# A GNN kernel: the gated stage also stores the rectified rows, and the feed-forward stage loads their finished sum

**Profiler page.** The page is one execution under the profiler, slowest core; times in us unless marked ns, Lnnn a source line. Parts: engine busy times, 40 slices in busy tenths (PEclk is TensorE's granted clock), DMA queues, the critical chain, the costliest instruction groups (busy, mean ns, idle before and its releaser), DMA issues. The chain is left out here.

```text
span 5675.6 us, 70401 instructions
## 1 busy us (share of the span) xinstructions
PE 3041.4 (54%) x13524; PEld 2066.9 (36%) x13524; DVE 2962.3 (52%) x12405; ACT 2758.6 (49%) x6914; POOL 3974.4 (70%) x3434
## 2 busy tenths in 40 slices
PE   1222221002555544999987888886888884222256
PEld 0111111001333333444444455443555553222245
DVE  3444444995333332888883333333999994010056
ACT  4555554993111111777763333334777773111168
POOL 4777775886777775777776888885555555777722
PEclk8555555555676666999998999998999997555589
DMA  7334334664343343333323444443222222333378
GB/s 260 87 88 88 88 88 95 223 224 127 89 89 86 87 90 70 106 110 112 107 87 102 95 96 93 93 94 74 96 96 98 98 98 57 60 59 60 56 245 308
DMA packets 390642, 621.81 MB, mean 110 GB/s; under 512 B 90280, under 2 KB 193900, under 8 KB 388912
## 3 DMA queue, kind: packets, MB, share of 16 engines
q0 software_dynamic: 188160, 247.73, 20.5%
q1 hardware_dynamic: 195096, 339.60, 18.8%
q10 hardware_dynamic: 7320, 33.78, 1.5%
HBM read 361.02 MB, written 259.84 MB: 109 GB/s over the span
## 5 line engine op out<-in xcount | busy, mean ns | idle before, releaser
L249 POOL DMA_INDIRECT agg<-msg_out,msg_target x392 | 629.0, 1605 | 158.1 <-issue 114.6
L225 PE MATMUL att_sums<-att_val,att_same 128*128 128x130 f32 x784 | 184.1, 428 | 750.2 <-ACT att_val L419 397.1
L225 PE MATMUL msg_p_sum<-msg_msg,msg_same 128*128 128x128 f32 x1568 | 294.3, 364 | 455.4 <-DVE msg_msg L743 455.3
L269 POOL DMA_INDIRECT msg_x_src<-x,msg_idx x392 | 399.3, 1019 | 149.3 <-issue 118.3
L269 POOL DMA_INDIRECT msg_x_dst<-x,msg_idx x392 | 387.6, 989 | 119.5 <-issue 118.9
L225 PEld LDWEIGHTS msg_p_sum<-msg_msg,msg_same 128*128 128x128 f32 x1568 | 271.3, 269 | 534.6 <-DVE msg_msg L743 275.4
L225 PEld LDWEIGHTS att_sums<-att_val,att_same 128*128 128x128 f32 x784 | 171.5, 331 | 762.5 <-issue 762.5
L225 PE MATMUL conv_sums<-conv_val,conv_same 128*128 128x128 f32 x784 | 181.4, 425 | 472.1 <-ACT conv_val L1507 235.8
L1426 PE MATMUL ff_p_o<-fw,ff_hid 128*128 128x128 f32 x2352 | 344.6, 314 | 124.2 <-DVE ff_hid L1338 124.2
L1338 DVE SCALAR_TENSOR_TENSOR ff_hid<-ff_pre 128x512 f32<-128x512 f32 x294 | 396.8, 1403 | 0.1
L1426 PEld LDWEIGHTS ff_p_o<-fw,ff_hid 128*128 128x128 f32 x2352 | 326.3, 225 | 146.9 <-DVE ff_hid L1338 104.7
(11 more groups left out here) (184 smaller groups left out, 10818.8 us busy)
## 6 DMA issues: line engine op xcount, KB each, us to landing
agg<-zero SPq DMA_DIRECT2D x147, 512.0 KB, 4.5
x<-gru_x POOLq DMA_DIRECT2D x98, 264.0 KB, 2.5
ff_x<-x SPq DMA_DIRECT2D x98, 264.0 KB, 2.7
x<-ff_x POOLq DMA_DIRECT2D x98, 262.0 KB, 2.5
nconv_x<-x SPq DMA_DIRECT2D x98, 262.0 KB, 4.8
natt_agg<-agg SPq DMA_DIRECT2D x98, 260.0 KB, 2.8
x<-natt_x POOLq DMA_DIRECT2D x98, 260.0 KB, 2.8
gru_x<-x SPq DMA_DIRECT2D x98, 260.0 KB, 2.7
```

The lines of the kernel that those rows point to most:

```text
L225: product = nc.tensor.matmul(sums[:, j, 0:columns], K.same[:, s, i, (j - first) * P:(j - first + 1) * P], rows[:, s, i, :], start=(i == fi ...
L249: pool.indirect_dma_start(table[:, :], bass.IndirectOffsetOnAxis(ap=K.target[:, s, j:j + 1], axis=0), out[:, s, j, :], None, compute_op=AL ...
L269: pool.indirect_dma_start(rows[:, s, j, :], None, source[:, :], bass.IndirectOffsetOnAxis(ap=K.idx[:, s, at + j:at + j + 1], axis=0)).then ...
```

**Timings so far.**

| what | value |
| --- | --- |
| time, median of 3 | 5686.26 us (5678.77 to 5691.72) |
| span of the profiled execution | 5675.6 us |
| busy, share of the span: PE / DVE / ACT / POOL | 54% / 52% / 49% / 70% |
| gated stage, from the first to the last tanh | 2258.9 to 2960.8 us |
| feed-forward stage, from the first to the last chunk of the leak | 3942.9 to 4735.4 us |

**Computes.**

```python
h = relu(layernorm(x));  x = x + L1(h, ...)      # messages, summed by target, then a gated update of the nodes
h = relu(layernorm(x));  x = x + L2(h, ...)      # messages, summed by target, then a feed-forward of the nodes

def L2(x, ...):                                  # x here is h
    x_  = layer_norm(x, ln1_g, ln1_b)
    m   = leaky_relu(concat([x_[dst], x_[src], dist]) @ conv_w1 + conv_b1) @ conv_w2 + conv_b2
    agg = segment_sum(m, dst)
    x   = x + agg                                # y in the kernel
    x_  = layer_norm(x, ln2_g, ln2_b)
    return x + leaky_relu(x_ @ ff_w1 + ff_b1) @ ff_w2 + ff_b2
```

**Patch.** The gated stage now also stores h (its tile h2) into the table agg[1], so the first message stage no longer clears that table and the message sums of the next stage are added onto h. The feed-forward stage loads y from there. ScalarE's rebuild of h and GpSimd's two adds that used it go; GpSimd keeps one add (x + bias row, into biased), and VectorE takes one more (biased + y, into rest). The moments of both layer norms come from one instruction for two rows, which reads them interleaved so that its even and odd halves are the two rows, and need no combining instruction behind it.

```diff
+def pair_stats(nc, stats, rows):
+
+
+    for i in range(T // 2):
+        last = nc.vector.bn_stats(stats[:, i, :], rows[:, 2 * i:2 * i + 2, :].rearrange("p t d -> p d t"))
+    return last
+
+
+def by_row(stats):
+
+    return stats.rearrange("p i (e c) -> p (i e) c", c=3)
...
-                sp.dma_start(block_of(clears, g), c["zero"][:, 0:clears.shape[2]]).then_inc(cleared, 16)
+                if clears is not None:
+                    sp.dma_start(block_of(clears, g), c["zero"][:, 0:clears.shape[2]]).then_inc(cleared, 16)
             sweep(sp, groups, step)
-            sp.wait_ge(cleared, 16 * groups)
+            if clears is not None:
...
-def nodes_gated(nc, c, x1_v, agg_v, x2_v, groups):
+def nodes_gated(nc, c, x1_v, agg_v, x2_v, y_v, groups):
...
-    h2 = sc.sb("h2", [P, 2, T, D])
+    h2 = sc.sb("h2", [P, RING, T, D])
...
                 pool.wait_ge(x2_ready, g + 1)
                 pool.dma_start(block_of(x2_v, g), x2[:, s, :, :].rearrange("p t d -> p (t d)")).then_inc(x2_out[s], 16)
+                pool.wait_ge(h2_ready, g + 1)
+                pool.dma_start(block_of(y_v, g), h2[:, s, :, :].rearrange("p t d -> p (t d)")).then_inc(h2_out[s], 16)
...
             def again(g, s):
                 dve.wait_ge(h2_ready, g + 1)
                 for j in range(T):
-                    last = nc.vector.bn_stats(stats_b[:, s % 2, j, :], h2[:, s % 2, j, :])
+                    last = nc.vector.bn_stats(stats_b[:, s % 2, j, :], h2[:, s, j, :])
...
-            def rectify(g, s):
+            def rectify(g, k, s):
                 act.wait_ge(off_ready, g + 1)
-                if past(g, 2):
-                    act.wait_ge(stats_b_ready, g - 1)
-                for j in range(T):
-                    last = nc.scalar.activation(h2[:, s % 2, j, :], x2[:, s, j, 0:D], ACT.Relu,
+                if past(g, RING):
+                    act.wait_ge(h2_out[s], 16 * k)
+                for j in range(T):
+                    last = nc.scalar.activation(h2[:, s, j, :], x2[:, s, j, 0:D], ACT.Relu,
                                                 scale=x2[:, s, j, D:D + 1], bias=x2[:, s, j, D + 1:D + 2])
                 last.then_inc(h2_ready, 1)
...
-def nodes_feedforward(nc, c, x2_v, agg_v, x3_v, groups, isq_all):
+def nodes_feedforward(nc, c, x2_v, y_v, x3_v, groups, isq_all):
     sc = Scope(nc, "ff")
     x = sc.sb("x", [P, RING, T, X2])
-    agg = sc.sb("agg", [P, RING, T, D])
-    h = sc.sb("h", [P, 2, T, D])
     y = sc.sb("y", [P, RING, T, D])
-    stats = sc.sb("stats", [P, 2, T, 6])
-    mom = sc.sb("mom", [P, 2, T, 2])
-    stats3 = sc.sb("stats3", [P, 2, T, 6])
-    mom3 = sc.sb("mom3", [P, 2, T, 2])
+    stats = sc.sb("stats", [P, 2, T // 2, 6])
+    stats3 = sc.sb("stats3", [P, 2, T // 2, 6])
...
-    rest = sc.sb("rest", [P, 2, T, D])
-    rest_b = sc.sb("rest_b", [P, RING, T, D])
+    biased = sc.sb("biased", [P, RING, T, D])
+    rest = sc.sb("rest", [P, RING, T, D])
...
+                    sp.wait_ge(biased_ready, g - RING + 1)
                     sp.wait_ge(rest_ready, g - RING + 1)
-                    sp.wait_ge(h_ready, g - RING + 1)
-                    sp.wait_ge(y_ready, g - RING + 1)
+                    sp.wait_ge(u_ready, g - RING + 1)
                     sp.sem_inc(sc.ticks, 1)
+                sp.dma_start(y[:, s, :, :].rearrange("p t d -> p (t d)"), block_of(y_v, g)).then_inc(y_in[s], 16)
                 sp.dma_start(x[:, s, :, :].rearrange("p t d -> p (t d)"), block_of(x2_v, g)).then_inc(x_in[s], 16)
-                sp.dma_start(agg[:, s, :, :].rearrange("p t d -> p (t d)"), block_of(agg_v, g)).then_inc(agg_in[s], 16)
...
-            def sums(g, k, s):
-                pool.wait_ge(h_ready, g + 1)
-                pool.wait_ge(agg_in[s], 16 * (k + 1))
+            def bias(g, k, s):
+                pool.wait_ge(x_in[s], 16 * (k + 1))
                 if past(g, RING):
-                    pool.wait_ge(u_ready, g - RING + 1)
-                nc.gpsimd.tensor_tensor(y[:, s, :, :], h[:, s % 2, :, :], agg[:, s, :, :],
-                                        ALU.add).then_inc(y_ready, 1)
-
-            def rests(g, s):
-                if past(g, 2):
-                    pool.wait_ge(rest_b_ready, g - 1)
-                pool.wait_ge(y_ready, g + 1)
-                nc.gpsimd.tensor_tensor(rest[:, s % 2, :, :], x[:, s, :, 0:D], y[:, s, :, :],
-                                        ALU.add).then_inc(rest_ready, 1)
-                pool.wait_ge(rest_ready, g + 1)
-                if past(g, RING):
-                    pool.wait_ge(sum_ready, g - RING + 1)
-                nc.gpsimd.tensor_tensor(rest_b[:, s, :, :], rest[:, s % 2, :, :], c["fb2_row"][:, :, :],
-                                        ALU.add).then_inc(rest_b_ready, 1)
-
-            def step(g, k, s):
-                if ahead(g, groups, 1):
-                    rests(g + 1, (s + 1) % RING)
-                if ahead(g, groups, 3):
-                    sums(g + 3, *after(k, s, 3))
+                    pool.wait_ge(rest_ready, g - RING + 1)
+                nc.gpsimd.tensor_tensor(biased[:, s, :, :], x[:, s, :, 0:D], c["fb2_row"][:, :, :],
+                                        ALU.add).then_inc(biased_ready, 1)
+
+            def step(g, k, s):
+                if ahead(g, groups, 2):
+                    bias(g + 2, *after(k, s, 2))
                 if past(g, 3):
                     store(g - 3, (s - 3) % RING)
-            sums(0, 0, 0)
-            rests(0, 0)
-            sums(1, 0, 1)
-            sums(2, 0, 2)
-            sweep(pool, groups, step, RING, 3)
+            bias(0, 0, 0)
+            bias(1, 0, 1)
+            sweep(pool, groups, step, RING, 2)
...
-                dve.wait_ge(rest_b_ready, g + 1)
+                dve.wait_ge(rest_ready, g + 1)
                 if past(g, RING):
                     dve.wait_ge(x3_out[s], 16 * k)
-                nc.vector.tensor_tensor(x3[:, s, :, 0:D], p_o[s % 2][:, :, :], rest_b[:, s, :, :],
+                nc.vector.tensor_tensor(x3[:, s, :, 0:D], p_o[s % 2][:, :, :], rest[:, s, :, :],
                                         ALU.add).then_inc(sum_ready, 1)
                 nc.vector.tensor_scalar(x3[:, s, :, D], isq_all[:, bass.ds(T * g, T)], 0.0, None,
                                         ALU.add).then_inc(isq_ready, 1)
                 dve.wait_ge(sum_ready, g + 1)
-                for j in range(T):
-                    last = nc.vector.bn_stats(stats3[:, s % 2, j, :], x3[:, s, j, 0:D])
-                last.then_inc(stats3_ready, 1)
-                dve.wait_ge(stats3_ready, g + 1)
-                dve.sem_inc(sc.ticks, 1)
-                for j in range(T):
-                    last = nc.vector.bn_aggr(mom3[:, s % 2, j, :], stats3[:, s % 2, j, :])
-                last.then_inc(mom3_ready, 1)
+                pair_stats(nc, stats3[:, s % 2, :, :], x3[:, s, :, 0:D]).then_inc(stats3_ready, 1)
...
-                nc.vector.scalar_tensor_tensor(x3[:, s, :, D + 2], mom3[:, s % 2, :, 0], -1.0, x3[:, s, :, D + 1],
-                                               ALU.mult, ALU.mult).then_inc(x3_ready, 1)
-
-            def moments(g, s):
-                dve.wait_ge(y_ready, g + 1)
-                for j in range(T):
-                    last = nc.vector.bn_stats(stats[:, s % 2, j, :], y[:, s, j, :])
-                last.then_inc(stats_ready, 1)
-                dve.wait_ge(stats_ready, g + 1)
-                dve.sem_inc(sc.ticks, 1)
-                for j in range(T):
-                    last = nc.vector.bn_aggr(mom[:, s % 2, j, :], stats[:, s % 2, j, :])
-                last.then_inc(mom_ready, 1)
+                nc.vector.scalar_tensor_tensor(x3[:, s, :, D + 2], by_row(stats3[:, s % 2, :, :])[:, :, 1], -1.0,
+                                               x3[:, s, :, D + 1], ALU.mult, ALU.mult).then_inc(x3_ready, 1)
+
+            def moments(g, k, s):
+                dve.wait_ge(y_in[s], 16 * (k + 1))
+                pair_stats(nc, stats[:, s % 2, :, :], y[:, s, :, :]).then_inc(stats_ready, 1)
...
+            def rests(g, s):
+                dve.wait_ge(biased_ready, g + 1)
+                nc.vector.tensor_tensor(rest[:, s, :, :], biased[:, s, :, :], y[:, s, :, :],
+                                        ALU.add).then_inc(rest_ready, 1)
 
             def step(g, k, s):
                 if ahead(g, groups, 2):
-                    moments(g + 2, (s + 2) % RING)
+                    moments(g + 2, *after(k, s, 2))
                 if past(g, 3):
                     append(g - 3, (s - 3) % RING)
                 if past(g, 2):
                     finish(g - 2, *before(k, s, 2))
                 if ahead(g, groups, 2):
                     affine(g + 2, (s + 2) % RING)
+                if ahead(g, groups, 1):
+                    rests(g + 1, (s + 1) % RING)
...
-            def rows(g, k, s):
-                act.wait_ge(x_in[s], 16 * (k + 1))
-                if past(g, 2):
-                    act.wait_ge(y_ready, g - 1)
```

(72 more changed lines are left out.)

**Predicted.** The prediction took VectorE to bound the feed-forward stage before the change and TensorE after it, at 6.2 us a group. Its terms summed as 5686 - 196 + 8 - 3 = 5495 us, range 5445 to 5555.

**Outcome.** New time over old: 0.9631, so faster.

The changed kernel takes 5470.88 us (median of 4 runs, 5463.63 to 5477.05) against 5682.52 us before (5677.13 to 5691.72): a ratio of 0.9631, with a 95% interval of 0.9614 to 0.9648, or 212 us less. The span of its profiled execution is 5475.4 us.

A forecast was written before the change was run, and what follows sets the result against it.

The forecast's parts named there:

- VectorE sets the pace before: Feed-forward stage before the change: VectorE, busy 94.97 of 100 us, sets the pace at 8.2 us a group.
- the excess of the leak: Feed-forward stage: three leak chunks take 4.16 us, slowed by contention with GpSimd's three adds; without it about 2.1 us.
- Dropping the combining passes and pairing the moments: Feed-forward layer norms on VectorE: dropped combining passes save 1.1 us a group, paired moments 0.3 us in all.
- The way feared to end slower: Interleaved read costs 1.1 us, not 0.35 (+29 us), and the gated-stage store is not hidden (+60 us): 5775 us; slower 0.03.
- VectorE's new add: Feed-forward stage: VectorE gains one add of about 0.75 us a group, estimated near an uncontended leak chunk.
- The one add left on GpSimd: Feed-forward stage: released after the preceding group's scale and offset, it runs beside the moments; the leak falls to about 2.1 us.
- VectorE comes to 5.5 us a group: Feed-forward stage, VectorE's sum after the change: 8.2 - 1.1 - 0.3 + 0.75 - 2.1 = 5.5 us a group.
- then TensorE binds, at about 6.2: Feed-forward stage after the change: TensorE, about 6.1 us busy at full clock, sets the pace at 6.2 us a group.
- The extra store of the gated stage: Gated stage: GpSimd's extra store, 0.61 us a group, falls into a 1.40 us wait; 0 to 20 us, 8 taken.
- the missing clears of the first message stage: First message stage, paced by GpSimd's indirect DMA: fewer clears give perhaps 3 us.
- The predicted gain of 196 us: Feed-forward stage: 98 groups, each 2.0 us shorter, 196 us less.

**Why the prediction was right, and where it was not.**

The main cause: before, VectorE set the pace of the feed-forward stage and stood still for about half of its longest work. The three chunks of the leak took 4.16 us a group, though 1.88 us is what they need; a chunk has two inputs in SBUF, the on-chip memory, and waited until a GpSimd add that ran beside it was over. The change leaves one of three adds on GpSimd, and that one no longer meets the leak, whose slowest chunk now takes 687 ns. With nothing but two GpSimd adds put back, whose result nobody reads, the changed kernel took 5630.2 us for 5470.9, 159 us of the 212 that had been gained; with four fills in their place, which keep GpSimd busy for the same share of the time but read nothing, 5478.2 us.

- *VectorE sets the pace before, and the excess of the leak is contention with GpSimd's adds.* Right, though in nearly every group two of the three adds met the leak and not all three. The trace shows more than was said: not a slowdown but a stop, each of the 186 slow chunks ending about 0.55 us after an add. The Trainium skill (SBUF — State Buffer, section "SBUF: two separate sides") calls the shared port pair an exclusive lock on which the second instruction fully blocks; the traces agree, with that same 0.55 us before and with two adds put back.
- *Dropping the combining passes and pairing the moments takes 1.4 us off VectorE.* Nearly right as work: a pair of instructions took 0.75 us where 0.7 was set, 1.3 us less a group, waits included. In time it is worth half: with the row-by-row moments alone put back the kernel took 5527.7 us, 57 us more, 0.63 us a group, because the wait for ScalarE's root and the stop of the offset (below) shrank as the work grew. The way feared to end slower, an interleaved read at 1.1 us, did not come about: it took 0.42.
- *VectorE's new add costs 0.75 us.* It took 0.68.
- *The one add left on GpSimd runs beside the moments, not the leak.* It misses the leak, but it was taken to cost nothing, and it holds VectorE's offset of 128x4 elements, which also has two inputs in SBUF, for 0.62 us instead of 0.16.
- *VectorE comes to 5.5 us a group; then TensorE binds, at about 6.2.* This step failed, though the group forecast at 6.2 us measured 6.06. VectorE's round is 6.06 us: the 0.46 us of the blocked offset and a wait of 0.27 us for ScalarE's root were missing from the sum, and the smaller terms, 0.2 us too high for the leak among them, took some of it back. TensorE's limit is lower than the 6.1 us worked out from its busy share: with a third of its last product left out the group stayed at 6.06 us with TensorE at 88% busy, and with one 0.68 us add less on VectorE, which also ended most of the offset's stop, it fell to 5.67 us with TensorE at 100% (5434.3 us in all). A busy share of 98% was no proof that TensorE bound. VectorE was set too low and TensorE too high, so it was luck that the size came out so near.
- *The extra store of the gated stage costs 8 us, the missing clears of the first message stage give 3 us.* Both show as nothing: that stage lasted 702.0 us for 701.9, with the store's issue taken out of GpSimd's wait for the tanh (140.2 us in all for 194.2), and the messages of the first message stage 834.5 us for 831.8.

The predicted gain of 196 us for the feed-forward stage compares with 205 us between the two profiles. Put back one at a time, the two adds are worth 1.64 us a group and the moments 0.63, together 2.27, while the whole change brought 2.11. The two need not sum to it, for the change also gave VectorE a new add, and the parts can overlap in the waits; no run separates these.

**What to carry to other kernels.**

When the same VectorE instruction has a median far above its minimum, set its ends beside the ends of GpSimd's instructions: an end that follows a GpSimd add by a constant time is a stop. Here dropping two adds ended it, and work that reads no SBUF (the fills) did not bring it back. Which engine binds is read by taking work off one engine and looking at the group, not from the busy share: here TensorE at 98% was the follower and VectorE at 94% the leader. After such a change, look at the small two-input instructions too, for one that falls beside the add that is left can take the stop over, as the offset did.

**What the runs showed of the hardware that was not expected.**

A GpSimd add stops a small two-input VectorE instruction as well as a large one: the offset of 128x4 elements took 0.62 us beside the add and 0.16 without. The add pays too, 1.28 us with little beside it and a median of 1453 ns in the run where two adds put back met the chunks of the leak. And two VectorE instructions that each read two rows interleaved took 0.75 us where four single-row ones took 0.87, so the interleaved read, 512 bytes or more from element to element, cost nothing that these runs show. Most of the saving, 1.06 of 1.3 us a group, lies in the combining passes that are no longer needed and the waits ahead of them.
